# A selective state-space stage: the first tile's scan and product kept in PSUM, and a prologue worked tile by tile

### Which function is being tuned?

```python
x  = in_proj_w @ ctx                         # per batch: 512 channels x 512 positions
u  = silu(causal_conv4(x) + conv_b)
dt_lo, Bm, Cm = split(x_proj_w @ u)          # 16 + 16 + 16 rows
delta = softplus(dt_proj_w @ dt_lo + dt_proj_b)
A = -exp(A_log)                              # 512 channels x 16 states
state = state * exp(delta_t * A) + (delta_t * u_t) * B_t   # over the positions t
y_t   = sum over the 16 states of state * C_t
y = (y + D * u) * silu(layernorm(x_residual))
```

### What was edited?

The scan of the first tile (w = 0) writes its result over dA in PSUM, and VectorE's product with C reads it there; the second tile's scan and product stay in SBUF and on GpSimd. The waits follow: ScalarE may refill a first tile's dA after the product (hC_done), and GpSimd may refill dBu after the next-but-one scan of the first tile instead of its product. In the prologue the four projected tiles get a bank each (two of psI, two of psY), the convolution goes tile by tile instead of by pairs, the state projection waits for each tile of u by itself, a one-column Silu runs early on ScalarE, and the steps of tiles 2 and 3 are split during pass 1 instead of ahead of pass 0.

```diff
+        def raw(e):
+            return psI[:, e, :] if e < 2 else psY[:, e - 2, :]
...
                 def project_states(nb):
-                    pe.wait_ge(u_done, DT * (nb + 1))
                     for e in range(DT):
+                        pe.wait_ge(u_done, DT * nb + (e + 1 if nb == 0 and e >= 2 else max(e + 1, 2) if nb == 0 else DT))
...
                 for e in range(DT):
-                    if e >= 2:
-                        pe.wait_ge(conv_done, e - 1)
                     for c in range(CK):
-                        mm = nc.tensor.matmul(psI[:, e % 2, :], w_in[:, c, e * P:(e + 1) * P], ctxP[:, 0, c, PAD:], start=(c == 0), stop=(c == CK - 1))
+                        mm = nc.tensor.matmul(raw(e), w_in[:, c, e * P:(e + 1) * P], ctxP[:, 0, c, PAD:], start=(c == 0), stop=(c == CK - 1))
...
                 act.wait_ge(par_in, 16)
+                nc.scalar.activation(warm[:], par[:, 0, 0:1], ACT.Silu)
...
-                for e in range(DT):
+                for e in range(W):
                     split_step(0, e)
                 soften(0, range(0, W), 1)
...
-                        if q >= RA:
+                        if q >= RA and w == 0:
+                            act.wait_ge(hC_done[0], g - RA // W + 1)
+                        elif q >= RA:
                             act.wait_ge(h_done, q - RA + 1)
                         nc.scalar.activation(dA[:, q % RA, :], delta[:, b % 2, e, :], ACT.Exp, scale=negA[:, e, n:n + 1]).then_inc(dA_done, 1)
+                    if b == 0 and j == 1:
+                        for e in range(W, DT):
+                            split_step(0, e)
...
                     if g >= RB:
-                        pool.wait_ge(hC_done[0], g - RB + 1)
+                        pool.wait_ge(h_done, W * (g - RB) + 1)
                         pool.wait_ge(hC_done[1], g - RB + 1)
...
-                        ins_ = nc.vector.tensor_scalar(acc[:, e, :], psI[:, e % 2, :], par[:, e, k:k + 1], None, ALU.mult)
+                        ins_ = nc.vector.tensor_scalar(acc[:, e, :], raw(e), par[:, e, k:k + 1], None, ALU.mult)
...
-                        ins_ = nc.vector.scalar_tensor_tensor(out=acc[:, e, late:], in0=psI[:, e % 2, 0:S - late], scalar=par[:, e, k:k + 1],
+                        ins_ = nc.vector.scalar_tensor_tensor(out=acc[:, e, late:], in0=raw(e)[:, 0:S - late], scalar=par[:, e, k:k + 1],
...
-                    nc.vector.tensor_tensor(hC[:, 0, g % RC, :], dBu[:, g % RB, 0, :], BC[:, g % RING, 1, :], ALU.mult).then_inc(hC_done[0], 1)
+                    nc.vector.tensor_tensor(hC[:, 0, g % RC, :], dA[:, W * g % RA, :], BC[:, g % RING, 1, :], ALU.mult).then_inc(hC_done[0], 1)
...
-                for pair in range(0, DT, 2):
-                    last = [None, None]
+                for e in range(DT):
+                    last = None
                     for k in reversed(range(DC)):
-                        for i in range(2):
-                            last[i] = convolve(pair + i, k, last[i])
+                        last = convolve(e, k, last)
...
-                        nc.vector.tensor_tensor_scan(dBu[:, g % RB, w, :], dA[:, q % RA, :], dBu[:, g % RB, w, :], 0.0, ALU.mult, ALU.add).then_inc(h_done, 1)
+                        h = dBu[:, g % RB, w, :] if w else dA[:, q % RA, :]
+                        nc.vector.tensor_tensor_scan(h, dA[:, q % RA, :], dBu[:, g % RB, w, :], 0.0, ALU.mult, ALU.add).then_inc(h_done, 1)
```

More of the change, by code:

```diff
@@ L112, in stage_ssm @@
         psI = ps("psI", [P, 2, S])
+        warm = sb("warm", [P, 1])
         dA = ps("dA", [P, RA, S])
```

### What did one profiled run look like?

One profiled execution on the slowest core, in us unless ns is written; L12 is line 12 of the kernel. 1 busy time (PEld: TensorE's weight loads), 2 busy tenths in 40 slices (PEclk: granted clock), 3 DMA queues, 4 the chain that ended last, 5 costly groups with the idle time before them and its releaser, 6 DMA issues. The chain is left out here.

```text
span 2086.8 us, 20868 instructions
## 1 busy us (share of the span) xinstructions
PE 1598.0 (77%) x6475; PEld 642.9 (31%) x6475; DVE 1461.0 (70%) x2049; ACT 878.9 (42%) x1132; POOL 854.0 (41%) x534
## 2 busy tenths in 40 slices
PE   5786976876661387289988988898899529898995
PEld 1232432322220232142244225323532213333332
DVE  4989989989986354558736854783587479655552
ACT  3645463463321110144643664365446234445442
POOL 2989989999955336130012003000300013243332
PEclk8897998988885699598999999999999869999997
DMA  6344444435557551400000000000000350000002
GB/s 206 106 119 121 129 120 121 132 108 133 132 117 167 150 102 72 167 1 1 2 11 1 2 10 2 1 1 11 1 1 1 70 125 0 1 0 0 0 0 81
DMA packets 65664, 131.74 MB, mean 63 GB/s; under 512 B 11536, under 2 KB 11792, under 8 KB 64800
## 3 DMA queue, kind: packets, MB, share of 16 engines
q1 hardware_dynamic: 49728, 95.81, 16.6%
q0 software_dynamic: 7168, 25.19, 5.4%
q10 hardware_dynamic: 8672, 9.50, 1.7%
HBM read 134.13 MB, written 12.87 MB: 70 GB/s over the span
## 5 line engine op out<-in xcount | busy, mean ns | idle before, releaser
L239 PE MATMUL ssm_psY<-ssm_hC,ident 128*128 128x512 f32 x512 | 276.5, 661 | 79.1 <-DVE ssm_hC L393 78.9
L338 POOL TENSOR_TENSOR ssm_dBu<-ssm_du,ssm_BC 128x1024 f32<-128x1024 f32 x128 | 313.9, 2453 | 28.6 <-DVE ssm_du L373 28.6
L437 DVE TENSOR_TENSOR_SCAN ssm_dBu<-ssm_dA,ssm_dBu 128x512 f32<-128x512 f32 x256 | 297.5, 1200 | 20.6 <-ACT ssm_dA L303 18.1
L1251 DVE TENSOR_REDUCE soft_next_mx<-soft_next_psS 128x1 f32<-128x512 f32 x384 | 248.2, 686 | 50.9 <-PE soft_next_psS L1139 48.5
L303 ACT ACTIVATE ssm_dA<-ssm_delta,ssm_negA 128x512 f32<-128x512 f32 x256 | 174.2, 689 | 257.5 <-DVE ssm_dBu L437 257.1
L1052 POOL TENSOR_TENSOR att_QS<-att_rot,att_QS 128x1024 f16<-128x1024 f32 x16 | 34.0, 2128 | 508.8 <-ACT att_QS L1041 508.8
L1572 POOL TENSOR_TENSOR mlp_both<-mlp_first,mlp_third 128x512 f32<-128x512 f32 x88 | 125.1, 1422 | 281.9 <-DVE mlp_first L1514 143.6
L1297 ACT ACTIVATE soft_next_Pr<-soft_next_psT 128x1024 f32<-128x1024 f32 x192 | 188.9, 1019 | 114.3 <-PE soft_next_psT L1166 114.1
L345 POOL TENSOR_TENSOR ssm_hC<-ssm_dBu,ssm_BC 128x512 f32<-128x512 f32 x128 | 214.6, 1676 | 24.4 <-DVE ssm_dBu L437 15.2
L1514 DVE SCALAR_TENSOR_TENSOR mlp_first<-mlp_psQ,mlp_s_gu,mlp_first 128x512 f32<-128x512 f32 x176 | 131.7, 748 | 126.5 <-ACT mlp_first L1550 116.5
L393 DVE TENSOR_TENSOR ssm_hC<-ssm_dBu,ssm_BC 128x512 f32<-128x512 f32 x128 | 194.7, 1521 | 8.0 <-PE ssm_psY L239 8.0
(11 more groups left out here) (285 smaller groups left out, 2383.3 us busy)
## 6 DMA issues: line engine op xcount, KB each, us to landing
ssm_BC<-bc_rows SPq DMA_DIRECT2D x128, 512.0 KB, 4.7
moe_W<-in_masksT POOLq DMA_DIRECT2D x32, 512.0 KB, 9.3
deq_words<-in_gate_upT SPq DMA_DIRECT2D x32, 176.0 KB, 14.2
moe_XP<-sorted_rows ACTq DMA_DIRECT2D x4, 1030.0 KB, 22.1
X<-in_x SPq DMA_DIRECT2D x4, 1024.0 KB, 10.7
moe_XP<-results SPq DMA_DIRECT2D x4, 1024.0 KB, 9.1
out_x<-X SPq DMA_DIRECT2D x1, 4096.0 KB, 12.5
mlp_Wd<-in_downT ACTq DMA_DIRECT2D x8, 352.0 KB, 20.2
```

The lines of the kernel that those rows point to most:

```text
L239: nc.tensor.matmul(psY[:, w, :], ident[:], hC[:, w, g % RC, :], start=False, stop=(n == DS - 1)).then_inc(summed, 1)
L338: nc.gpsimd.tensor_tensor(dBu[:, g % RB], du[:, b % 2, hh * W:(hh + 1) * W, :], BC[:, g % RING, 0, :].unsqueeze(1).broadcast_to([P, W, S]) ...
L437: nc.vector.tensor_tensor_scan(dBu[:, g % RB, w, :], dA[:, q % RA, :], dBu[:, g % RB, w, :], 0.0, ALU.mult, ALU.add).then_inc(h_done, 1)
L1251: nc.vector.tensor_reduce(mx[:, m % 3, qt, j:j + 1], psS[:, i % 2, :], AX.X, ALU.max).then_inc(maxed, 1)
```

### How long did it take before?

| What | Measured |
|---|---|
| The profiled execution's own time; its span | 2088.97 us; 2086.8 us |
| Busy over the span: PE, DVE, ACT, POOL | 77%, 70%, 42%, 41% |
| Busy from 350 to 400 us: PE (118 instructions), DVE, ACT, POOL | 50.00, 48.91, 22.94, 49.47 us; granted clock 1.00 |
| Busy from 450 to 470 us: PE (17 instructions), DVE, ACT, POOL | 12.13, 20.00, 5.54, 19.75 us; granted clock 0.66 |
| Scans, L437 on DVE, 256 of them | 297.5 us busy, 1200 ns mean |
| Sums into psY, L239 on PE, 512 records | 276.5 us busy, 661 ns mean |
| Convolution of the next batch, L174 on PE, 192 records | 94.0 us busy, 613 ns mean |
| exp(delta * A), L303 on ACT, 256 of them | 174.2 us busy, 689 ns mean |
| dBu, L338 on POOL, 128 of them | 313.9 us busy, 2453 ns mean |
| Second tile's hC, L345 on POOL, 128 of them | 214.6 us busy, 24.4 us idle before them |

### What happened to the run time?

Faster: a run takes 2.7% less time than it did.

The changed kernel took 2031.98 us (median of four runs, 2030.27 to 2033.51), the kernel before 2087.65 us beside it: a ratio of 0.9731, 95% interval 0.9707 to 0.9754, or 55.7 us less.

A forecast was written before the change was run, and what follows sets the result against it. The prediction took GpSimd to bound the passes, before and after. From 2086.6 us it took 58 for the passes, added 20 for TensorE and took 9 for the prologue: 2040 us, between 2022 and 2062.

The forecast's parts named there:

- the sizes (0.68 and 3.53 us): In the passes: VectorE's product falls from 1521 ns to 0.68 us, GpSimd's pass from 3.98 to 3.53 us.
- the mechanism: In the passes: VectorE's product of two SBUF operands and GpSimd's operations hold each other up; a PSUM operand avoids this.
- The bound after: In the passes: GpSimd stays the bound at 3.53 us a pass, with VectorE at 3.1 us.
- What TensorE takes back: Passes with convolution (3.4 to 4.1 us on TensorE) and backlog at eight half boundaries: 20 us of the gain lost.
- the 58 us: In the passes: gain from GpSimd's shorter pass, 0.45 us less in each of 128 passes.
- The prologue: Before the first dBu: state projection overlaps the gates and steps move behind the start, so it starts some 9 us earlier.
- The predicted limit: In the prologue: the statistics on VectorE limit any gain beyond the 9 us.
- The way to a slower kernel: First tile's scan into its own PSUM bank takes twice as long: VectorE's pass 4.3 us, about 2115 us; slower: chance 0.03.

### Why was the prediction right, and where a term was off?

**The main cause.** Before the change VectorE multiplied the first tile's scan with C from two SBUF operands, and that operation and GpSimd's took turns: each pass was 2.31 us (GpSimd's delta * u * B), then about 0.45 us of VectorE's product, then 1.22 us of GpSimd's product, 3.98 us in all. With one operand in PSUM the product runs beside GpSimd: its mean fell from 1521 to 667 ns, GpSimd's product from 1676 to 1263 ns, and the pass to 3.53 us. With the passes' edits alone the kernel took 45.0 us less than before (2043.36 us), of 55.7 us for the whole change. The prediction had the sizes (0.68 and 3.53 us) and the mechanism, and two runs bear it out: a changed kernel whose product read SBUF again while the scan stayed in PSUM took 2078.07 us, one whose product read PSUM while the scan went back to SBUF took 2029.49 us, against 2031.98 us with both. VectorE alone did not set the pace before: with GpSimd's product cut to half its columns that kernel took 55.3 us less.

The Trainium skill, "SBUF — State Buffer", section "Who interferes with whom", says that a VectorE instruction with two SBUF inputs contends with a GpSimd instruction that reads SBUF, and that one with at most one SBUF input, outside what it calls the 2-port perf modes, does not. The traces agree: 1.81 us for the product with two SBUF operands issued during GpSimd's delta * u * B, 0.67 us for the one with a PSUM operand.

**The bound after.** The prediction had GpSimd as the bound, with VectorE at 3.1 us a pass. Right: with VectorE making both products in every fourth pass the kernel took 17.7 us less than the changed one (2014.27 us). VectorE has more room than was thought: where it catches up, its passes start 2.83 us apart (first-tile scans at 293.94, 296.77 and 299.60 us).

**What TensorE takes back.** The prediction took off 20 us of the 58 us, and put them down to TensorE's passes with convolution and its backlog at the half boundaries. The size was near (0.45 us in 128 passes are 57.6 us, and the passes gained 44.2, so 13.4 us are missing), but by luck, since the cause was another. TensorE kept up where it was fully busy, as the busy time of each engine in a stretch of the changed kernel shows (PE, PEld, DVE, ACT, POOL with instructions, then the granted clock, the DMA share and GB/s):

```profile
200.00:230.00 30.00, 30.00 (x71) 13.26 (x70) 25.40 (x28) 16.41 (x24) 29.50 (x18) 1.00 0.59 147
```

TensorE is busy throughout, at the full 2.4 GHz, and GpSimd for 29.50 of the 30 us: the passes there still take 3.5 us, but for one with 0.50 us of waiting. Of GpSimd's idle time before its product only 4.5 us end with TensorE (7.0 before); VectorE's scans end 34.1 us (15.2 before). Four of those waits, one of 3.41 and three of 4.48 us, 16.9 us in all, follow VectorE's addition of delta's two parts, which still has two SBUF operands. Without them the idle time is 22.4 us, no more than the 24.4 us before, so TensorE's backlog took nothing more in all than it did before.

At a change of batch the addition had taken 3.35 us before, where it came next after one GpSimd operation. After the change it was passed by GpSimd operations until GpSimd had nothing ready, and took 7.36 us. It no longer holds up a delta * u * B on GpSimd, which gave 6.8 us back, so it cost some 10 us net; most of the rest of the 13.4 us was never to be had: GpSimd's products gained 53.0 us and not 57.6, since some of them had been short before. With a PSUM operand for that addition and for delta * u, in a kernel that leaves out a part of delta, the time was 2013.64 us, 18.3 us less; that includes what delta * u had cost all along.

So the step that failed is the cause of this term: the gain of curing one operation with two SBUF operands was partly given back by another of the kind that was left, not by TensorE. TensorE has at most an indirect share: VectorE's wait for its sums ahead of the gating of y rose from 2.3 to 11.9 us, and what of that reaches GpSimd was not measured by a run of its own.

**The prologue.** Predicted 9 us, measured 11.05 us in the traces and 10.4 us with the prologue's part alone. The predicted limit, the layer norm's statistics on VectorE, ends at 36.39 us, but VectorE then waits 1.08 us for ScalarE's Ln: the statistics are nearly, not quite, what is last. The 2 us here and the some 6 us by which the term of 20 us was too large make up the distance of the forecast (2040 us) from 2031.98 us.

**The way to a slower kernel.** The prediction's strongest rival was that a scan that writes into the PSUM bank that it reads takes twice as long. It takes 1223 ns against 1194 for the scan into SBUF, 0.03 us a pass.

### What carries over to other kernels?

Where VectorE and GpSimd both multiply SBUF tensors in a loop, look at the start and end of each operation, not at busy shares: here a product of 1.8 us took 0.67 us with one operand in PSUM, and 0.66 us with both in SBUF where GpSimd had just ended, so it was mostly waiting. A pass was then the sum of what takes turns, not the larger of the two engines. When the frequent one of such operations is cured, look for the rare ones that remain, since they may now wait longer (3.35 to 7.36 us here). With the turns gone, the work can be shared out again: a quarter of GpSimd's products moved to VectorE and the addition of delta moved to TensorE gave a further 33 us (1998.96 us against 2031.98 us).

### What was not expected of the hardware?

A VectorE operation with two SBUF operands that waits for GpSimd does not always come next. In the kernel before, the product with C that was issued while GpSimd's delta * u * B (dBu) ran got its turn as soon as that dBu ended, in pass after pass. In the changed kernel the addition of delta's parts, issued at 278.09 us, also while a dBu ran, was passed by two GpSimd operations that started at 279.73 and 280.96 us without a gap, and ran only when GpSimd had to wait for a semaphore. At the first change of halves an addition of half the width took 8.80 us instead of the 1.23 us that it took in the prologue. Yet the product delta * u, issued at 288.20 us during a GpSimd product, came next at once. The same half-width addition came next, in 1.75 us, in the version with the addition moved to TensorE at the changes of batch and a quarter of GpSimd's products moved to VectorE (1998.96 us), and took 10.88 us in the one with a fifth moved (2019.94 us). Which of these an operation meets was not settled; that it may be passed by more than once is what the traces show.
